# Gated cross-attention and quantised FFN block: mask, centring and normalising on ScalarE, gamma on GpSimd, a constant in the value matmul, new queue orders

**Trace summary.** How to read it: one execution, slowest core, us unless ns; L and a number is a source line. 1 busy time by engine, 2 the same in 40 slices (tenths; PEclk the granted TensorE clock), 3 DMA queues, 4 the chain that set the end, 5 groups by cost and what they waited for, 6 DMA issues and landing times. The chain is left out here.

```text
span 405.7 us, 8042 instructions
## 1 busy us (share of the span) xinstructions
PE 298.9 (74%) x2228; PEld 257.2 (63%) x2228; DVE 367.3 (91%) x1884; ACT 242.3 (60%) x585; POOL 263.1 (65%) x371
## 2 busy tenths in 40 slices
PE   1455657586869698795978796968879696957994
PEld 0134546476758587684867685867668584946883
DVE  4959697999999999999999999999999999965673
ACT  3765687655567574747485665748474748353234
POOL 6219688666859595968777686959596877616000
PEclk9999995598989989899989799899989899968899
DMA  8950020202011020303020201103030300000001
GB/s 251 256 159 2 1 64 0 63 2 64 2 31 33 0 79 0 78 0 78 2 77 2 75 3 23 56 1 77 0 78 0 78 2 14 2 13 2 13 15 39
DMA packets 26682, 17.55 MB, mean 43 GB/s; under 512 B 3544, under 2 KB 26636, under 8 KB 26639
## 3 DMA queue, kind: packets, MB, share of 16 engines
q1 hardware_dynamic: 26639, 17.05, 15.8%
HBM read 14.95 MB, written 2.10 MB: 42 GB/s over the span
## 5 line engine op out<-in xcount | busy, mean ns | idle before, releaser
L1143 DVE MATCH_REPLACE8 wk<-top,wk 128x154 f32<-128x154 f32 x384 | 113.2, 303 | 0.0
L1137 DVE MAX8 top<-wk 128x8 f32<-128x154 f32 x384 | 91.1, 304 | 0.0
L651 PE MATMUL ps_a<-hid,diag 128*128 128x128 f32 x648 | 89.6, 288 | 0.0
L651 PEld LDWEIGHTS ps_a<-hid,diag 128*128 128x128 f32 x648 | 83.3, 196 | 3.0 <-issue 1.9
L587 PE MATMUL ps_s<-kbd,qT 128*128 128x308 f32 x128 | 50.8, 530 | 15.7 <-ACT qT L917 9.1
L421 POOL TENSOR_SCALAR keep<-wk 128x616 bf16<-128x616 f32 x30 | 52.8, 1759 | 0.0
L874 ACT ACTIVATE ex<-ps_s,negmax 128x154 f32<-128x154 f32 x128 | 47.8, 391 | 0.0
L587 PEld LDWEIGHTS ps_s<-kbd,qT 128*128 128x128 f32 x128 | 27.6, 239 | 28.1 <-issue 15.7
L881 ACT ACTIVATE exT<-ps_b 128x640 f32<-128x640 f32 x31 | 21.8, 703 | 28.2 <-PE ps_b L607 28.2
L1143 DVE MATCH_REPLACE8 wk<-top,wt 128x154 f32<-128x154 f32 x128 | 37.1, 302 | 0.0
L691 PE MATMUL ps_m<-ident_h,xi 128*128 128x128 f16 x32 | 5.4, 262 | 41.7 <-ACT xi L930 41.7
(11 more groups left out here) (158 smaller groups left out, 739.0 us busy)
## 6 DMA issues: line engine op xcount, KB each, us to landing
wt<-in_fside_Bx8xSxS_dram SPq DMA_DIRECT2D x16, 616.0 KB, 4.5
out_dram<-res SPq DMA_DIRECT2D x16, 128.0 KB, 4.4
xs<-in_x_dram SPq DMA_DIRECT2D x1, 1792.0 KB, 9.6
hid<-in_L_ffn_w_dram SPq DMA_DIRECT2D x1, 1024.0 KB, 7.8
hid<-in_L_ffn_w_dram SPq DMA_DIRECT2D x2, 512.0 KB, 8.6
xs<-in_x_dram SPq DMA_DIRECT2D x1, 256.0 KB, 5.6
ctx_main<-in_ctx_dram SPq DMA_DIRECT2D x1, 256.0 KB
gam<-in_L_xattn_gamma_dram SPq DMA_DIRECT2D x1, 128.0 KB, 5.6
```

The source lines that it names most:

```text
L651: mm = pe.matmul(y_ps(s)[:, c], diag[:, c, k], hid[:, c, ds(col + k, P)], start=False, stop=(k == 2))
L1137: found[h] = step(dve.max(top8[:, h], src[:, u, h]))
L1143: ins = dve.match_replace(wk[:, u, h], top8[:, h], src[:, u, h], KNOCKED)
```

**Old kernel.**

| | before |
|---|---|
| time, median of 3 (lowest to highest) | 409.2 us (407.99 to 409.68) |
| profiled execution: its own time, its span | 408.01 us, 405.7 us |
| mean granted TensorE clock of the span | 0.916 |
| VectorE busy in the span | 367.3 us (91%) |
| TensorE matmul busy | 298.9 us (74%) |
| GpSimd busy | 263.1 us (65%) |
| ScalarE busy | 242.3 us (60%) |
| stretch 100 to 340 us (11 rounds): VectorE, TensorE, GpSimd, ScalarE busy | 238.3, 191.6, 179.5, 150.5 us |

**Reference program.**

```python
# x: (2, 1024, 256)  ctx: (2, 154, 256)  fside: (2, 8, 1024, 154), all float32
def xattn(q, k, v, attention_weight, gamma, beta):          # 8 heads of 32
    scores = einsum('bhqd,bhkd->bhqk', split(q), split(k))
    probs = softmax(scores, axis=-1)
    rank = argsort(argsort(-attention_weight, axis=-1), axis=-1)
    probs = probs * (rank < 32)                              # keep the 32 largest of 154
    probs = probs / (sum(probs, axis=-1, keepdims=True) + 1e-5)
    out = merge_heads(einsum('bhqk,bhkd->bhqd', probs, split(v)))
    return layernorm(out) * gamma + beta

def ffn(x, w1, conv_w, conv_b, w2):                          # 256 -> 1024 -> 256
    h = bit_linear(x, w1)      # rows of x to 8 bits by their largest |x|, w1 to -1, 0, 1
    h = silu(depthwise_conv1d(h, conv_w, conv_b))            # 3 taps along the sequence
    return bit_linear(h, w2)

x = x + tanh(g_xattn) * xattn(layernorm(x), ctx, ctx, fside, gamma, beta)
x = x + tanh(g_ffn) * ffn(layernorm(x), w1, conv_w, conv_b, w2)
```

**Change tried.** The mask (1.0 where the weight is the sentinel) is made on ScalarE as a Relu with a scale and a bias. Exp writes its row sum into a spare column of `ex_rem`, whose row in the value operand holds 1e-5, so the value matmul adds the renormalising constant and VectorE's `denominator` goes. Centring by mean times rstd moves from VectorE into the ScalarE passes `scale_attention` and `normalise`, with a shift made on GpSimd; gamma is a GpSimd multiplication. The orders of `one` on ScalarE, GpSimd, TensorE and VectorE change. On VectorE, `knock_out(2)` goes behind the attention steps and the z row scale, and the x1 steps stand in front of and between the parts of `largest(3)` and `knock_out(3)`.

```diff
@@ GpSimd: set-up
             for j in range(HG):
+                pool.memset(vrem[SLOT * j:SLOT * j + SLOT, :, :, j, DH:VW], RENORM_EPS).then_inc(pool_step, 1)
+                pool.wait_ge(pool_step, 2 * j + 2)
                 pool.memset(vrem[SLOT * j:SLOT * j + REM, :, :, j, DH:VW], 1.0).then_inc(pool_step, 1)
@@ GpSimd
+            def make_shift(t, k):
+                pool.wait_ge(rstd_done[k], t + 1)
+                pool.tensor_scalar(mshift[:, k:k + 1], mv[:, k, 0:1], rstd[:, k:k + 1], -1.0, ALU.mult,
+                                   ALU.mult).then_inc(shift_done[k], 1)
@@ GpSimd: keep_top
                     heads = slice(HG * g, HG * g + HG)
-                    pool.tensor_scalar(keep[:, heads], wk[:, v, heads], KNOCKED, None,
-                                       ALU.is_equal).then_inc(mask_done, 1)
+                    pool.wait_ge(exp_done, H * t + HG * (g + 1))
                     pool.wait_ge(mask_done, 2 * t + g + 1)
-                    pool.wait_ge(exp_done, H * t + HG * (g + 1))
@@ GpSimd: add_attention
+                pool.wait_ge(att3_done, t + 1)
+                if not first(t):
+                    pool.wait_ge(x1_done, t)
+                pool.tensor_tensor(att2[:], att3[:], gam[:], ALU.mult).then_inc(gam_done, 1)
+                pool.wait_ge(gam_done, t + 1)
                 pool.wait_ge(xb_done, t + 1)
-                pool.wait_ge(att3_done, t + 1)
-                pool.tensor_tensor(xs[:, ds(t, 1)], xs[:, ds(t, 1)], att3[:].unsqueeze(1), ALU.add).then_inc(x1_done, 1)
+                pool.tensor_tensor(xs[:, ds(t, 1)], xs[:, ds(t, 1)], att2[:].unsqueeze(1), ALU.add).then_inc(x1_done, 1)
@@ GpSimd: one
                 if live(t):
                     keep_top(t, v)
+                if live(s):
+                    rescale_hid(s)
+                if live(i - LAG_OUT - 1):
+                    add_output(i - LAG_OUT - 1, v)
                 if live(f):
                     mean_root(f)
...
-                if live(s):
-                    rescale_hid(s)
+                if live(i - LAG_OUT):
+                    twice_silu(i - LAG_OUT)
                 if live(f):
                     make_rstd(f, 0)
                     shift(f)
...
-                if live(i - LAG_OUT):
-                    twice_silu(i - LAG_OUT)
...
                 if live(t):
                     make_rstd(t, 1)
+                    make_shift(t, 1)
                     add_attention(t)
...
-                if live(i - LAG_OUT - 1):
-                    add_output(i - LAG_OUT - 1, v)
                 if live(t):
                     make_rstd(t, 2)
+                    make_shift(t, 2)
                     scale_diagonal(t)
-                if live(i) and not (isinstance(i, int) and i == NT - 1):
-
-                    pool.wait_ge(top_done, 2 * i + 2)
-                    pool.tensor_tensor(turn[:], eps_col[:], eps_col[:], ALU.add).then_inc(turn_done, 1)
@@ TensorE
-            def attention(t, v):
+            def attention(t, v, i=None):
                 exT_turn(t, v, 0)
+                if i is not None and live(i):
+                    scores(i, 1)
                 exT_turn(t, v, 1)
@@ TensorE: one
-                if live(i):
+                if i == 0:
                     scores(i, 1)
                 if live(t):
-                    attention(t, v)
+                    attention(t, v, i)
                 if live(y):
                     convolve(y, range(HALF))
                 if live(s):
                     turn_z(s)
                 if live(f):
                     turn_q(f)
-                    scores(f, 0)
+                    if not live(s):
+                        scores(f, 0)
...
                 if live(y):
                     convolve(y, range(HALF, HC))
                 if live(s):
                     turn_zi(s)
+                    second_product(s, t + 1)
+                    if live(f):
+                        scores(f, 0)
                 if live(t):
                     turn_xi(t, s, f)
-                if live(s):
-                    second_product(s, t + 1)
@@ ScalarE
+            def mask(t, v, g):
+                heads = slice(HG * g, HG * g + HG)
+                act.wait_ge(top_done, 2 * t + g + 1)
+                if first(t):
+                    act.wait_ge(pool_const, CONSTS)
+                else:
+                    act.wait_ge(keep_done, 2 * t + g - 1)
+                act.activation(keep[:, heads], wk[:, v, heads], ACT.Relu, scale=KNOCKED_SCALE,
+                               bias=knocked_col[:]).then_inc(mask_done, 1)
@@ ScalarE: exps
                     act.activation(ex[:, u, h, 0:S2], sc_v[:, j // 2, j % 2], ACT.Exp, bias=negmax[:, u, h:h + 1],
-                                   accum_out=zsum[:, u, h:h + 1]).then_inc(exp_done, 1)
+                                   accum_out=ex_rem[:, u, h, REM:REM + 1]).then_inc(exp_done, 1)
@@ ScalarE: scale_attention, normalise
-                act.activation(att3[:], att2[:], ACT.Copy, scale=rstd[:, 1:2]).then_inc(att3_done, 1)
+                act.activation(att3[:], att[:], ACT.Identity, scale=rstd[:, 1:2],
+                               bias=mshift[:, 1:2]).then_inc(att3_done, 1)
+
+            def normalise(t):
+                act.wait_ge(shift_done[2], t + 1)
+                if not first(t):
+                    act.wait_ge(xi_in, t)
+                    act.wait_ge(xi_done, t)
+                act.activation(xn[:], xs[:, ds(t, 1)].rearrange("p a d -> p (a d)"), ACT.Identity, scale=rstd[:, 2:3],
+                               bias=mshift[:, 2:3]).then_inc(xn_done, 1)
@@ VectorE: one
-                largest(2, u, range(H))
...
-                a = denominator(t, v)
-                knock_out(2, u, range(0, 2))
-                a = inverse(a)
-                knock_out(2, u, range(2, 4))
+                a = inverse(t)
+                largest(2, u, range(0, 2))
                 renormalise(t, a)
-                knock_out(2, u, range(4, 5))
+                largest(2, u, range(2, 4))
                 a = attention_stats(t)
-                knock_out(2, u, range(5, 6))
+                largest(2, u, range(4, 6))
                 spread(1, a)
-                knock_out(2, u, range(6, 8))
-                centre(t)
-                largest(3, u, range(0, 4))
+                largest(2, u, range(6, 8))
                 if live(s):
                     a = widest_mid(s)
-                largest(3, u, range(4, 6))
+                knock_out(2, u, range(0, 1))
                 if live(s):
-                    a, dq = scales_mid(u, a)
-                largest(3, u, range(6, 8))
+                    a, _ = scales_mid(u, a)
+                knock_out(2, u, range(1, 2))
                 if live(s):
                     inverse_mid(u, a)
+                knock_out(2, u, range(2, 8))
+                a = result_stats(t)
+                largest(3, u, range(0, 1))
+                spread(2, a)
+                largest(3, u, range(1, 8))
+                a = widest_in(t)
                 knock_out(3, u, range(0, 1))
-                a = result_stats(t)
+                a = scales_in(t, a)
                 knock_out(3, u, range(1, 2))
-                spread(2, a)
-                knock_out(3, u, range(2, 5))
-                a = normalise(t)
-                knock_out(3, u, range(5, 6))
-                a = widest_in(a)
-                knock_out(3, u, range(6, 7))
-                a = scales_in(t, a)
-                knock_out(3, u, range(7, 8))
                 inverse_in(a)
+                knock_out(3, u, range(2, 8))
```

More of the change, by code:

```diff
@@ L24 @@
 KNOCKED = -3.4028234663852886e38
+KNOCKED_SCALE = -(2.0 ** -104)
+KNOCKED_UNIT = 2.0 ** 24 - 2.0
 LN_EPS = 1e-5
@@ L104, in gated_block @@
         vareps = sb("vareps", [P, 3])
-        turn = sb("turn", [P, 1])
+        mshift = sb("mshift", [P, 3])
+        knocked_col = sb("knocked_col", [P, 1])
         rstd = sb("rstd", [P, 3])
@@ L241, in gated_block @@
         rstd_done = [sem(f"rstd_done{k}") for k in range(3)]
-        turn_done = sem("turn_done")
+        shift_done = [sem(f"shift_done{k}") for k in range(3)]
+        gam_done = sem("gam_done")
+        xn_done = sem("xn_done")
         xb_done = sem("xb_done")
@@ L286, in gated_block @@
         LAG_OUT = 4
-        CONSTS = 9 + 2 * B
+        CONSTS = 10 + 2 * B
         HALF = HC // 2
@@ L506, in one @@
                     keep_top(t, v)
+                if live(s):
+                    rescale_hid(s)
+                if live(i - LAG_OUT - 1):
+                    add_output(i - LAG_OUT - 1, v)
                 if live(f):
                     mean_root(f)
-                if isinstance(i, int) and i in (1, 2):
+                if i in (1, 2):
                     bias_rest(i - 1)
-                if live(s):
-                    rescale_hid(s)
+                if live(i - LAG_OUT):
+                    twice_silu(i - LAG_OUT)
                 if live(f):
@@ L515, in one @@
                     shift(f)
```

(96 more changed lines are left out.)

21 lines of the change are left out of this document (9 added, 12 removed).

**Estimate beforehand.** VectorE bounds the old steady stage; after the change a 23.9 us loop through the other engines would. Twelve rounds add 25 us, the first three gain 2.5, the drain stays: 432 us, taken as 428 for possibly overcounted waits, range 403 to 437.

**After the run.** Change in run time: +2.1%.

The kernel became slower: 417.8 us (median of 4, 417.61 to 425.95) against 409.3 us before (407.99 to 409.68). The ratio is 1.021, with a 95% interval of 1.018 to 1.024. Some executions of a kernel, like the one of 425.95 us here, run more than 1.5% slower than its fastest; the medians count them and the ratios leave them out.

The account below looks back on a forecast made before the run.

Parts of the forecast that it names:

- The direction: Whole kernel: predicted slower, with chance 0.70, against 0.23 for faster and 0.07 for within 0.5%.
- VectorE's saving, 0.8 us a round: VectorE, each round: centring, normalising and the small denominator leave it, counted as 0.8 us because they overlap their neighbours.
- A round cannot reach 21.0 us: Steady rounds: 21.0 us is VectorE's best round, but the other engines' loop of 23.9 us is longer.
- the long loop: Copy of h through ScalarE, GpSimd and TensorE to the next copy of h: 23.9 us, against VectorE's 21.0.
- twelve times 2.1 us lost: Twelve rounds hold the full loop, each 2.1 us longer than the round before the change: +25 us.
- the second and the first product: TensorE's two products in the loop, priced at 1.9 us each.
- The third term, copy of h to plus-one: ScalarE's stretch of the loop: four 1.03 us passes, four exps, two exT copies, waits, small passes: about 8.2 us.
- the wait that the prediction named: VectorE would wait for the z transposes before its wide maximum; no separate size given.
- The first three rounds would gain 2.5 us: Start of the kernel: the first three rounds gain about 2.5 us, outside the twelve that hold the full loop.
- The drain stays: End of the kernel: its time is unchanged.
- The strongest way to the other side: Loop has missed overlap and falls under 21 us; VectorE stays full, saving counts every round: 397 us; faster had chance 0.23.

**Why the prediction had the direction right and the size wrong.**

**The main cause.** The moved operations take 0.8 us a round off VectorE, but put ScalarE and GpSimd steps into chains whose results VectorE asks for in the same round, and VectorE's new order asks for x1 earlier, ahead of work that used to stand in front of the question. In rounds 1 to 3 VectorE is idle 16.6 us instead of 6.0, and those rounds take 8.7 us more. Counted from the start of the round, the attention's result x1 comes about when it came before (20.8 and 19.5 us into rounds 1 and 2, against 20.8 and 19.9). Behind it stand 5.3 us of VectorE's work instead of 3.6, which is 5.15 us over three rounds, and a new wait for the normalised x1 of 2.25, 2.25 and 0.40 us, because in rounds 1 and 2 ScalarE normalises only behind 1.94 us of weight copies. Less the 1.3 us by which x1 comes earlier in the three rounds, that is the 8.7 us. The runs agree with this account. With the old order on ScalarE alone in rounds 1 and 2 these two fell from 55.4 to 51.5 us, 2.6 us of it from the wait for the normalised x1. With all four old orders they fell to 50.3 us, with 4.2 us less work behind x1 and 1.9 us less waiting for the normalised x1; x1 came 1.0 us later. Before the change they took 47.9 us.

In the eleven steady rounds the change nearly cancels itself and costs 2.4 us in these two traces. That figure depends on how many rounds meet a lower clock: two runs with the same steady program took 243.3 and 246.9 us there, against 243.6 us.

**The direction: in part luck.** The forecast had the steady rounds lose 25 us and the start gain 2.5. Had the start gained that, the measured 2.4 us of the steady rounds would have been cancelled and the kernel would have kept its time.

**VectorE's saving, 0.8 us a round: right.** Rounds at full clock took 21.48 us, of which 0.40 us is a wait, so 21.08 us of work against 21.89 us. Over eleven rounds that is 8.9 us.

**A round cannot reach 21.0 us: right, but for a reason that the prediction did not have.** It expected the long loop in the way. In every steady round VectorE waits 0.40 us for the normalised x1. From the x1 statistics over rstd, shift and ScalarE's pass to the maximum it takes 2.65 us, and VectorE has work of its own for only 2.25 of them. Eleven times that is 4.4 us.

**The step that failed: a loop through ScalarE, GpSimd and TensorE of 23.9 us, twelve times 2.1 us lost. Mechanism right, size wrong.** The loop runs from the copy of h over plus-one, GpSimd's product, half a convolution and the two products of TensorE back to the copy of h. The steady rounds took 21.48 us at full clock and 22.75 to 23.32 us otherwise, so eleven of them lost 2.4 us and not 23. Three terms of the sum were too large. I priced the second and the first product at 1.9 us each from a stretch in which TensorE ran at the lower clock. After the change they run at the higher one:

```profile
211.88 1.05 PE L691 MATMUL ps_o<-w2T,ziT 128*128 128x256 bf16 x8 [1.12 <-ACT ziT L950]
...
214.38 0.28 PE L702 MATMUL ps_m<-ident_h,xi 128*128 128x128 f16 x2 [0.42 <-ACT xi L957]
...
215.15 1.07 PE L719 MATMUL ps_b<-xiT,w1T 128*128 128x128 bf16 x16 [0.48 <-ACT xiT L1008]
```

The step behind starts 0.88 us after the start of the second product (first row) and 1.24 us after that of the first product (last row), 1.7 us less together. The third term, copy of h to plus-one, took 7.55 us in a round at full clock instead of 8.2. Together that is 2.3 of the 2.4 us from 23.9 to 21.5.

The 21.5 us still hold a wait, as any path once round must last as long as the round. The row between the two products shows it: TensorE waits for the quantised x, 0.42 us here and 0.46 us in the next round, which ran at full clock. So the predicted path itself takes no more than 21.0 us at full clock and does not bind there. It comes near to binding halfway: in that next round the z transposes end at 227.62 us, and VectorE asks for z at 227.71 us. That leaves 0.09 us in front of VectorE's maximum over z, the wait that the prediction named.

**What I left out: the loop feels the clock.** In the round from 192.78 to 215.60 us the granted clock fell to half from about 196.6 to 200.0 us, after TensorE had been busy only 0.74 of 2.20 us:

```profile
194.00:196.20 2.20, 0.74 (x5) 0.53 (x5) 2.20 (x15) 2.20 (x11) 2.20 (x4) 1.00 0.94 214
196.20:198.20 2.00, 1.92 (x4) 1.20 (x5) 2.00 (x13) 1.53 (x3) 2.00 (x1) 0.60 0.41 133
198.20:200.20 2.00, 2.00 (x12) 1.98 (x10) 2.00 (x9) 0.67 (x2) 0.89 (x2) 0.55 0.02 4
200.20:202.20 2.00, 2.00 (x20) 2.00 (x20) 2.00 (x15) 2.00 (x5) 0.38 (x2) 1.00 0.00 0
```

In it lie the scores and the second exT transposes, the next lines, set beside the same steps of the following round:

```profile
196.28 2.15 PE L598 MATMUL ps_s<-kbd,qT 128*128 128x308 f32 x4 [0.82 <-ACT ex L901]
198.22 1.06 PE L617 MATMUL ps_b<-ident,ex 128*128 128x128 f32 x4
...
219.10 1.30 PE L598 MATMUL ps_s<-kbd,qT 128*128 128x308 f32 x4 [0.82 <-ACT ex L901]
220.24 0.60 PE L617 MATMUL ps_b<-ident,ex 128*128 128x128 f32 x4
```

After the change the second exT copy, the copy of y, the plus-one and GpSimd's product come behind them. Copy of h to plus-one took 8.92 us in this round instead of 7.55, and VectorE asks for z 1.23 us too early:

```profile
206.21 1.23 DVE L1286 TENSOR_REDUCE amax<-ps_b 128x1 f32<-128x1024 f32 x1 [1.23 <-PE ps_b L731]
```

Before, the half clock fell mostly on the second and the first product, as in the rows of 1.91 us, and VectorE did not wait behind them: eight of eleven rounds had a clock of 0.92 and took 21.88 to 21.89 us. After, the five rounds with a lower clock took 7.4 us more than five at full clock. With VectorE's maximum over z put 0.9 us later such rounds still took 22.2 to 23.0 us, which shows that the loop binds and not the place of that one wait. Why the clock falls in some rounds and not in others stays open. That the two levels are the engine's gate follows the Trainium skill, "TensorE: Matmul & The Clock Gate", section "What's actually happening": the array's clock is gated to 1.2 or 2.4 GHz by how busy it has been, and nothing in between; the trace agrees, with a granted clock of 0.50 in every half microsecond from 196.8 to 199.8 us and 1.00 from 200.3 us on, and scores of 2.15 us against 1.30.

**The first three rounds would gain 2.5 us: wrong, they lost 8.7 us.** I took VectorE's saving there as free: the wait for the normalised x1 and the work that the new order leaves behind x1 were put at nothing, and so was the set-up work in the other queues. In round 2 GpSimd's 2.75 us of diagonals stand ahead of the attention's shift, so that x1 did not come earlier although the attention's mean did, by 5 us; and ScalarE's 1.94 us of weight copies stand ahead of the normalising. This error and the one in the loop had opposite signs. So the sum was: 8.7 us at the start; in the steady rounds 8.9 us of work less, 4.4 us of waits and 7.4 us of clock rounds more, less 0.5 us that one round of before lost the same way: 2.4 us.

**The drain stays: right** in these two traces, 67.25 and 67.1 us; two other runs with the same program there took 64.8 and 64.9 us.

**The strongest way to the other side, the loop hidden and 397 us:** at full clock the loop was indeed hidden, but the round stayed at 21.5 us and not 21.0 for the wait of 0.40 us, lower clock brought the loop back in five rounds, and the start took more than the rest could give.

**What was not settled.** Putting the old orders back in rounds 1 and 2 recovers 5.2 us there, but round 3 gives 1.9 us back at the change-over. With the old orders in every round, rounds 1 and 2 took 48.1 us, yet the kernel 431.5 us, and 15.1 us of the loss lie in rounds 3 and 4, unexplained. Neither VectorE's old order alone nor GpSimd's diagonals behind the attention's shift was tried; they would price the work behind x1 and the time of x1 one by one. Which of the moved operations costs most at the start was not tried one by one.

**What to carry to other kernels.**

Taking work off the full engine pays only if its results come back by the time that engine asks; follow the loop from one tile to the next through all queues, and price it at both clocks of TensorE: a loop as long as the round turned a stretch of half clock that had cost nothing into 1.3 us or more. Look at set-up rounds by themselves: long passes that only occur there stand in the same in-order queue as a small step just moved onto it, here 2.75 us on GpSimd and 1.94 us on ScalarE. An earlier question does not bring the answer earlier: the work moved behind it (1.7 us a round here) is then added after the wait. When an engine waits for a moved step, look at what that step waited for in its turn before blaming what stands ahead of it. Look for the place of each moved operation again: in the old orders, with the normalising behind a tanh, these took 431.5 us against 417.8. And a path followed once round always sums to the round, so look for the waits in it before calling it the one that binds.

**What the runs showed of the hardware.**

The granted clock fell to half in the middle of a kernel whose TensorE was busy 72% of the time, and not in every round: TensorE paused at the same place in the rounds that began at 192.78 and at 215.60 us, and only in the first did the clock fall, for the stretch from about 196.6 to 200.0 us. Where the slowed steps stood on the loop, the round was 1.3 to 1.8 us longer; before the change, with VectorE not waiting behind them, rounds at clock 0.92 and 1.00 both took 21.89 us. With the tanh moved a round earlier, most steady rounds had a mean clock of 0.86 and took 23.9 us. ScalarE makes the 128x616 mask in 0.80 us, where GpSimd took 1.76 us.
